# Eight result buffers instead of two, and a straight-line last addition

### What does this kernel compute?

```python
x = x + tanh(g_xattn[0]) * cross_attention(layernorm(x), ctx)     # first layer
x = x + tanh(g_ffn[0]) * quantised_conv_ffn(layernorm(x))
x = x + tanh(g_xattn[1]) * patch_depool(layernorm(x), ctx)        # second layer
# the experts, over all 4096 tokens t
weights, sel = top_k(h @ Wg, 2); weights = softmax(weights)
out_e = relu(h @ W1[e] + b1[e]) @ W2[e] + b2[e]                   # for each expert e
x = x + tanh(g_ffn[1]) * sum_k weights[t, k] * out_e[sel[t, k], t]
```

### What does the change do?

Each of the eight groups gets a place of its own in a tensor whose contents are no longer needed by then (`wv_lo`, `attnT`, `ffn`, `ctxT_hi`, `w_out`) and a semaphore of its own. The eight loads are issued in a row with no wait between them. The loops over groups on ScalarE's, VectorE's and SyncE's queues become straight lines, with addresses that are constants. VectorE's wait at the end of each group is gone; the one between the first and the second result of a token stays.

```diff
-        yg = pads[:, :, :].rearrange("p t d -> p (t d)")[:, 0:4 * GB * D].rearrange("p (i b k d) -> p i b k d", i=2, b=GB, k=2)
+        def results_at(of, i=0):
+            return of[:, 2 * GB * D * i:2 * GB * D * (i + 1)].rearrange("p (b k d) -> p b k d", b=GB, k=2)
...
+        yg = [results_at(wv_flat), results_at(wv_flat, 1), results_at(attnT_flat), results_at(attnT_flat, 1),
+              results_at(ffn_flat), results_at(ffn_flat, 1), results_at(ctx_flat), results_at(w_out_flat)]
@@ SyncE
-            with sp.Fori(0, NG) as t:
+            for t in range(NG):
                 sp.wait_ge(m["moe_sum"], 2 * GB * (t + 1))
-                sp.dma_start(out_v[t], x_res[:, bass.ds(GB * t, GB), :]).then_inc(m["stored"], 16)
+                sp.dma_start(out_v[t], x_res[:, GB * t:GB * t + GB, :]).then_inc(m["stored"], 16)
@@ ScalarE
-            for i in range(2):
-                act.dma_start(yg[:, i, :, :, :], y_v[i]).then_inc(m[f"got{i}"], 16)
-            with act.Fori(1, NG // 2) as u:
-                for i in range(2):
-                    act.wait_ge(m["moe_sum"], 2 * GB * (2 * u + i - 1))
-                    act.dma_start(yg[:, i, :, :, :], y_v[2 * u + i]).then_inc(m[f"got{i}"], 16)
+            for t in range(NG):
+                act.dma_start(yg[t], y_v[t]).then_inc(m[f"got{t}"], 16)
@@ VectorE
-            def add(u, i):
-                t = 2 * u + i
-                dve.wait_ge(m[f"got{i}"], 16 * (u + 1))
+            for t in range(NG):
+                dve.wait_ge(m[f"got{t}"], 16)
                 for kk in range(2):
+                    if kk == 1:
+                        dve.wait_ge(m["moe_sum"], 2 * GB * t + GB)
                     for jb in range(GB):
                         x_at = x_res[:, GB * t + jb, :]
-                        dve.scalar_tensor_tensor(x_at, yg[:, i, jb, kk, :], gp[:, 3 + kk, bass.ds(GB * t + jb, 1)],
+                        dve.scalar_tensor_tensor(x_at, yg[t][:, jb, kk, :], gp[:, 3 + kk, GB * t + jb:GB * t + jb + 1],
                                                  x_at, ALU.mult, ALU.add).then_inc(m["moe_sum"], 1)
-                    dve.wait_ge(m["moe_sum"], 2 * GB * t + GB * (kk + 1))
-            with dve.Fori(0, NG // 2) as u:
-                for i in range(2):
-                    add(u, i)
```

More of the change, by code:

```diff
@@ L237, in build @@
         pads = sb("pads", [128, PADS, DX])
-        yg = pads[:, :, :].rearrange("p t d -> p (t d)")[:, 0:4 * GB * D].rearrange("p (i b k d) -> p i b k d", i=2, b=GB, k=2)
+        def results_at(of, i=0):
+            return of[:, 2 * GB * D * i:2 * GB * D * (i + 1)].rearrange("p (b k d) -> p b k d", b=GB, k=2)
+        wv_flat = wv_lo[:, :, :].bitcast(F32).rearrange("p c n -> p (c n)")
+        attnT_flat = attnT[:, :, :, :].rearrange("p a c s -> p (a c s)")
+        ffn_flat = ffn[:, :, :].rearrange("p a n -> p (a n)")
+        ctx_flat = ctxT_hi[:, :, :, :].bitcast(F32).rearrange("p a c j -> p (a c j)")
+        w_out_flat = w_out[:, :, :].rearrange("p c d -> p (c d)")
+        yg = [results_at(wv_flat), results_at(wv_flat, 1), results_at(attnT_flat), results_at(attnT_flat, 1),
+              results_at(ffn_flat), results_at(ffn_flat, 1), results_at(ctx_flat), results_at(w_out_flat)]
         bank = [ctx.enter_context(nc.psum_tensor(f"bank{i}", [128, 512], F32)) for i in range(8)]
@@ L282, in build @@
             scattered0 scattered1 n_done rows_known tiles_known padded xt_in0 xt_in1 xt_in2 xt_in3 xT_out xT_in
-            h_out w1_in w2_in hbT_in y_out ye_in ye_st0 ye_st1 ye_st2 ye_st3 pads_ready id_ready out_id got0 got1""".split()
+            h_out w1_in w2_in hbT_in y_out ye_in ye_st0 ye_st1 ye_st2 ye_st3 pads_ready id_ready out_id got0 got1 got2 got3 got4 got5 got6 got7""".split()
         m = {n: sem(n) for n in names}
```

### What does the profiler show before the change?

One profiled execution on the slowest core, in us unless ns is written; L12 is line 12 of the kernel. 1 busy time (PEld: TensorE's weight loads), 2 busy tenths in 40 slices (PEclk: granted clock), 3 DMA queues, 4 the chain that ended last, 5 costly groups with the idle time before them and its releaser, 6 DMA issues.

```text
span 922.3 us, 24078 instructions
## 1 busy us (share of the span) xinstructions
PE 805.7 (87%) x6244; PEld 687.5 (75%) x6244; DVE 621.1 (67%) x2437; ACT 546.5 (59%) x2177; POOL 422.7 (46%) x848
## 2 busy tenths in 40 slices
PE   6999999999999999999999999998753499999920
PEld 5888888888887888887888787767532489999920
DVE  3745777777777777877777777778764455555535
ACT  5486767676776676776666676656511266666610
POOL 3012455445556445556545555544553144444420
PEclk9899999999999999999999999989865699999965
DMA  6410000000000000000000000000440122222236
GB/s 189 125 42 9 8 15 17 17 15 14 14 17 21 17 14 14 15 17 21 15 14 11 11 14 14 11 14 11 144 107 12 49 61 63 63 61 62 63 108 186
DMA packets 44417, 39.11 MB, mean 42 GB/s; under 512 B 10706, under 2 KB 38220, under 8 KB 44236
## 3 DMA queue, kind: packets, MB, share of 16 engines
q1 hardware_dynamic: 34296, 23.91, 8.9%
q0 software_dynamic: 4352, 8.95, 2.9%
q10 hardware_dynamic: 5664, 5.02, 1.8%
HBM read 25.74 MB, written 12.12 MB: 41 GB/s over the span
## 4 chain that ended last, share of the span: by engine, by line
PE 76%; DVE 11%; issue 5%; DMA 4%; POOL 2%; ACT 2%; DVEq 1%; SPq 0%; POOLq 0%; ACTq 0%
PE bank L682 11%; PE bank L683 9%; PE bank L684 9%; PE bank L855 8%; PE bank L732 8%; PE bank L865 7%; PE bank L705 6%; PE bank L829 5%; PE bank L713 5%; DMA pads<-ye_d 2%; DVE z L1209 1%; DVE raw_x L1120 1%; PE bank L723 1%; PE bank L847 1%; PE bank L756 1%
## 5 line engine op out<-in xcount | busy, mean ns | idle before, releaser
L941 ACT ACTIVATE probs<-bank,neg_top 128x78 f32<-128x78 f32 x512 | 157.9, 321 | 5.5 <-DVE neg_top L1146 4.9
L502 POOL TENSOR_SCALAR var_x<-mv_x 128x1 f32<-128x1 f32 x96 | 33.1, 344 | 269.7 <-DVE mv_x L1125 268.8
L927 ACT ACTIVATE probsT<-bank 78x512 f32<-78x512 f32 x128 | 76.1, 594 | 125.2 <-PE bank L713 125.1
L579 POOL DMA_INDIRECT ye_d<-ye,row_out x72 | 70.3, 977 | 96.5 <-DVE row_out L1388 91.9
L941 ACT ACTIVATION_READ_ACCUMULATOR probs<-bank,neg_top 128x1 f32 x512 | 103.3, 202 | 0.0
L1146 DVE TENSOR_REDUCE neg_top<-bank 128x4 f32<-128x312 f32 x128 | 59.7, 466 | 57.4 <-PE bank L705 56.9
L705 PE MATMUL bank<-G,hT 128*128 128x312 f32 x256 | 93.1, 445 | 0.5 <-ACT G L970 0.5
L732 PE MATMUL bank<-probsT,V 78*64 78x128 f32 x1024 | 85.6, 289 | 1.5 <-ACT V L955 1.1
L855 PE MATMUL bank<-xtT,w_now 128*128 128x128 f32 x576 | 83.0, 288 | 3.7 <-issue 2.0
L682 PE MATMUL bank<-ctxT_hi,A_lo 128*128 128x308 f32 x256 | 83.7, 327 | 1.3 <-DVE ctxT_lo L1213 1.3
L1012 ACT ACTIVATE hbT<-bank,w_now 128x128 f32<-128x128 f32 x288 | 81.7, 373 | 0.5 <-PE bank L855 0.5
(11 more groups left out here) (230 smaller groups left out, 2217.3 us busy)
## 6 DMA issues: line engine op xcount, KB each, us to landing
xt<-xe_d SPq DMA_DIRECT2D x72, 64.5 KB, 1.8
pads<-ye_d ACTq DMA_DIRECT2D x8, 512.0 KB, 4.6
patch<-ctx SPq DMA_DIRECT2D x34, 77.0 KB
rows<-ctx SPq DMA_DIRECT2D x30, 77.0 KB
G<-L_ffn_W SPq DMA_DIRECT2D x1, 2048.0 KB, 8.5
out<-x_res SPq DMA_DIRECT2D x8, 256.0 KB, 3.9
ye_d<-ye,row_out POOLq DMA_INDIRECT x72
G<-L_xattn_Wkv SPq DMA_DIRECT2D x1, 1024.0 KB, 6.4
```

The lines of the kernel that those rows point to most:

```text
L927: act.activation(probsT[:, t % 2, :, :].rearrange("p h s -> p (h s)"), PT[0:JN, :], ACT.Copy)\
L941: ins = act.activation(probs[:, s % 3, i, :], SC[s % 2][:, JN * i:JN * i + JN], ACT.Exp, bias=neg_top[:, s % 2, i:i + 1], accum_out=den[:, ...
```

### How fast was the old version?

| | before |
|---|---|
| time, median of 3 | 930.37 us (924.65 to 932.58) |
| the profiled execution, its own time | 924.12 us |
| its span | 922.3 us |
| PE busy | 805.7 us (87%) |
| VectorE (DVE) busy | 621.1 us (67%) |
| ScalarE (ACT) busy | 546.5 us (59%) |
| DMA, mean rate over the span | 42 GB/s |

### Faster or slower?

Faster: a run takes 1.1% less time than it did.

| | before | changed |
|---|---|---|
| median | 927.38 us (924.22 to 933.49, 14 runs) | 917.15 us (914.15 to 922.62, 14 runs) |
| ratio, 95% interval | 1 | 0.9887 (0.9865 to 0.9908) |
| profiled execution: own time, span | 924.12, 922.3 us | 919.71, 917.9 us |
| issue of the last scatter to the end | 884.40 to 922.3 = 37.9 us | 890.08 to 917.9 = 27.8 us |
| first addition's start to last one's end | 891.73 to 919.35 = 27.62 us | 897.22 to 915.12 = 17.90 us |

The changed kernel is 10.5 us faster (927.38 x 0.0113; 8.5 to 12.5 by the interval). The two profiled spans differ by only 4.4 us. That comes from the part the change does not touch: in the changed kernel's trace the last scatter was issued 5.7 us later, and over all the traces here that moment lies between 884.4 and 893.9 us.

The account below looks back on a forecast made before the run. The prediction took the chain of result loads and VectorE additions after the last scatter as the bound. Additions 8.4 us shorter, less 0.2 us for loads, gave 8.2 us off 930.4: 922.2 us, range 917.5 to 927.5.

Parts of the forecast that it names:

- The size of VectorE's part: Additions behind the last scatter: eight groups in straight line take 19.2 us, 8.4 us less than 27.6.
- About 2.4: VectorE's time in us for one group in straight line: 1.14 + 0.15 + 1.14 less 0.08 of overlap.
- the rows: Profile timeline after the last scatter before the change, source of the 1.14, 0.15 and 0.08 us per group.
- The 0.2 us set aside: Loads behind the last scatter run ahead of the additions with little to spare; 0.2 us may be lost.
- the sum: Forecast saving behind the last scatter: 8.4 us from the additions, less 0.2 us for the loads, 8.2 us.
- The rival: Engines work on all eight loads at once; first lands near 902, not 891.5; about 932.5 us; no separate chance given.
- The 1.7 us a group: Load time per group from the queue's share, 10.9% of 123 us or 13.4 us, against 2.4 us of additions.

Follow-up runs that it names:

- the one-pass loops: Changed kernel with VectorE's additions in four loops of one pass each, their addresses still constants: 918.16 us in one run, stretch 17.89 us.

### Where the prediction held, and where it missed

The kernel went from 927.38 to 917.15 us (ratio 0.9887, 0.9865 to 0.9908). Below, "the stretch" is the time from the first addition's start to the last one's end, in one profiled execution of each kernel; it fell from 27.62 to 17.90 us. The forecast was 922.2 us, 8.2 us off the 930.4 us then known, with 917.5 to 927.5 as the range; the measured median lies 0.35 us below it.

**The main cause** is that the loads no longer wait for additions, as was forecast. A load had waited for the additions that emptied its buffer, so VectorE stood 7.1 us in three waits for results. With the loads issued in a row but VectorE's additions left with the old waits and register addresses, the kernel took 922.62 us, ratio 0.9946, and the stretch was 22.05 us; three group-end waits of 0.43 us now showed where the waits for results had been. With the loads alone gated again in the changed kernel, three waits of 1.98 to 2.71 us came back and the stretch rose from 17.90 to 25.09 us. So the early loads are worth 5.6 to 7.2 of the stretch's 9.7 us, and the straight line the other 2.5 to 4.2, by which of the two is made first. The straight line alone brings only 2.5 us, since with gated loads the additions of every second group run beside a load and speeding them up gains nothing.

**The size of VectorE's part was the step that failed.** The prediction put a group in straight line at 2.4 us and the stretch at 19.2 us; it took 2.23 and 17.90 us. Two errors of 0.4 and 1.05 us, less 0.15 us by which 18.8 fell short of the measured 18.95 us, make up the 1.3 us:

- "About 2.4" stood for 1.14 + 0.15 + 1.14 - 0.08 = 2.35 us. Eight times 2.35 is 18.8 us, and the kernel with loads in a row, register addresses and no group-end wait measured 18.95 us. So the rows gave that case well, and rounding threw away 0.4 us.
- This is the larger part. The prediction took no saving from constant addresses, because the starts of additions, 0.26 us apart, looked like VectorE's own pace. That reading was right: four additions take 1.14 us either way. But the 0.15 us of idle time behind the wait between first and second results was carried over as if it were the price of a wait. It was mostly register work: with registers the next addition starts 0.14 us after the one waited for, with constants 0.02 us after. Over eight waits, constants took the stretch from 18.95 to 17.90 us, 0.13 us a wait.

The 0.2 us set aside for loads that might not keep up were not needed either. Some 0.4 us more was gained outside the stretch, where the sum had nothing: 0.2 us before the first addition, where 0.28 us between a load's landing and the addition, mostly register work, became 0.03, and 0.2 us behind the last one, which all kernels with the straight lines show (2.7 to 2.8 us to the end in place of 2.95).

**The wait at each group's end** was forecast as part of the sum, at about 0.27 us of idle time and 0.08 of lost overlap. With register addresses and the loads in a row, its removal was worth 3.1 us (22.05 to 18.95), 0.44 us each of seven; three of the seven in that run also had an extra register load behind them (0.43 us idle against 0.27). With constants, putting it back cost 0.12 us each (17.90 to 18.76). So constant addresses and the removal of the wait share a gain: much of what the group-end wait cost was the register work behind it.

**The loads kept up, and in order.** The rival was that the DMA engines would work on all eight loads at once, so that the first landed near the last and the saving was gone at 932.5 us. The first load landed 4.8 us after its issue, with five more issued behind it by then, and VectorE never waited for one again. The 1.7 us a group that the prediction took from the queue's share came close: by the share 12.8 us for eight were measured, 1.6 us a group, against 2.23 us of additions. The landings themselves came 1.5 us apart at first and 2.2 us at the end, so the loads' lead stopped growing at 3.8 us. The Trainium skill, "DMA: Bandwidth & Descriptors", section "Queues, rings and completion order", states that each engine takes the descriptors of a ring in order and changes between queues packet by packet; the order of the landings agrees.

**The starting point** moved too. The median of before was 930.37 us over the three runs known then and 927.38 us over fourteen. Alone that would have made the time 3 us lower; the 2 us by which the saving was undersized did the rest. Either one alone would have left the time within the range. The high median of the first three runs lies within the run-to-run spread and was bad luck; the undersized saving was not. The saving of 1.1% also put the outcome on "faster by over 1%", which had been given 0.35 against 0.58 for "within 1%".

### What carries over to other kernels?

At the end of a kernel, where tensors of earlier stages are dead, look for room to load everything at once: with two buffers, a gated load exposes the part of its latency (4.7 us here) that exceeds the additions of the group in the other buffer (2.4 us). That was 2.3 to 2.4 us here, once in a pair of groups. Speeding up the consumer brings less while the gate stands: 2.5 us of the stretch here, against 4.2 us with the gate gone. Where a profile shows idle time behind a completion wait, see whether the queue has register work there before taking it as the price of waiting; constant addresses took it from 0.14 to 0.02 us here. Moving the register work ahead of the wait was not tried.

### What did the runs show of the hardware that was not expected?

- Later issues in the row of loads took longer, with more loads under way; what holds them is not shown. On ScalarE's queue the eight issues took 0.40 and 0.53 us (`wv_lo`), 0.53 and 0.92 (`attnT`), 0.87 and 1.40 (`ffn`), 1.34 and 1.89 us (`ctxT_hi`, `w_out`). With the loads gated, the last two took 0.46 us each. So the queue was held until 900.5 us for loads that need not all be issued by then. It had nothing else to do here.

```profile
912.17 0.46 ACTq L1041 DMA_DIRECT2D ctxT_hi<-ye_d  x1
914.39 0.46 ACTq L1041 DMA_DIRECT2D w_out<-ye_d  x1
```

- The jumps of the one-pass loops cost nothing where no wait stood right before them: the stretch was 17.89 us with them and 17.90 us without. Behind a wait and a jump the next addition came 0.27 to 0.29 us later.
- The stores were slow while the loads ran: the first, issued at 899.57, landed 6.8 us later, and the last 2.3 us after its issue. Only the last one sets the end, so this cost nothing.
